# A one-core graph-and-attention layer: features in three products, clipped on ScalarE, transposed rows, x added in PSUM, a feed-forward end on 2 x 64 rows, 14 whole steps

## The chip, the core and the metric

The kernel runs on one core of a Trainium2 chip. A core has a matrix engine (TensorE, PE in the profile), a vector engine (VectorE, DVE), a scalar engine (ScalarE, ACT), GpSimd (POOL) and SyncE (SP), which here only issues transfers. Each works through its own queue in order, and semaphores tie the queues together. The metric is the device time of one launch in microseconds (us).

## What is computed

```python
xn = _layernorm(x)                                   # x: 128 x 768, fp32
x = x + gnn(xn, W1, a_src1, a_dst1, b1, W2, a_src2, a_dst2, b2, edges) + mix(xn, qkv_w, qkv_b, proj_w, proj_b, proj_mat)
x = x + ffn(_layernorm(x), in_weight, in_bias, out_weight)

# gnn: two graph attention layers over 4096 edges of 128 nodes; 8 heads of 768, elu, then one head of 768
h = (x @ W).reshape(n, H, C)
e = leaky_relu(alpha_s[src] + alpha_d[dst], 0.2); alpha = segment_softmax(e, dst)
out = segment_sum(h[src] * alpha, dst) + b
# mix: 12 heads of 64, 256 features each
feat(t) = relu(t @ proj_mat.T / sqrt(256)) + 1e-3
out = (feat(q) @ (feat(k).T @ v)) / (feat(q) @ feat(k).sum()) ; out @ proj_w.T + proj_b
# ffn: 768 -> 48 -> 768
h = gelu(x @ in_weight.T + in_bias); out = h @ out_weight
```

## The kernel before

All weights stream once from HBM in 120 loads of 128 x 768 fp32 (384 KB), one for each **step**: 6 steps for head 0, 18 for q, k and v, 42 for heads 1 to 7, 48 for layer 2 and 6 for the output projection. A step multiplies a 128 x 128 stationary tile by its 128 x 768 weights into one half of `acc`. Most steps are **split**: ScalarE rounds the weights to fp32r (`w_hi`, L321), VectorE takes the rest (`w_lo`, L505), and TensorE makes three fp32r passes of two 384-column matmuls each. A step in the list `WHOLE` is instead multiplied in fp32 straight from `raw` (two matmuls, four records in the trace), and then neither engine has to split it. Split steps run through 7 buffers and loads through 12; a raw buffer is loaded again when its `w_lo` is made (or, for a whole step, when it is multiplied).

Everything else is hung between the steps by hand: at step i each engine's queue gets the stages whose number is due. `HEAD_AT`, `BESIDE_AT` and `TAIL_AT` say how many steps behind the last one of a head each attention stage stands, `PAIR_STARTS` and `PAIR_AT` do so for the six pairs of mix heads. On ScalarE's queue the cast for step i+6 stands behind the stages of step i, on VectorE's the subtraction for step i+5. So a stage that waits holds back the casts behind it.

The places that the change touches:

- **Row of source scores** (`source_rows`, L751): a column broadcast to 128 x 128 times the identity, an fp32 matmul with two records.
- **Features** (`pair_features`, L774): for each pair four fp32 matmuls, the two heads of the pair on rows 0 to 63 and 64 to 127 of the array; then one instruction of VectorE, `max(z + eps, eps)` from PSUM (L580). `wk` is the PSUM tile shared by the features, the aggregations of the heads (L764) and the turns of q, k and ao (L643): its next user waits until the last one's reader is done.
- **Start**: 13 warming matmuls (L657), the norm of x, five small tiles `pick`, eight one-hot comparisons (`hot_run`, L473) and `xT_lo` (L500) on VectorE; then the count of edges on TensorE, then the split steps from step 5.
- **End**: the last matmuls (L832) fill `acc`; VectorE adds x for each half (L625) and takes statistics (L627); TensorE turns the halves (L651), ScalarE copies them (L435), TensorE makes the 48 hidden rows (L843), ScalarE copies them (L437), VectorE scales them by the row of 1/std (L632), ScalarE makes gelu (L440), TensorE the output in parts of 512 and 256 columns (L852), VectorE adds the residual (L635), SyncE stores.

## Time and profile before

| | us |
|---|---|
| median of three runs (185.26 to 186.33) | 185.48 |
| the profiled execution, own time | 185.34 |
| its span, first to last instruction | 183.6 |
| TensorE, weight loads, VectorE, ScalarE busy | 176.9, 162.2, 161.7, 139.2 |

The span lies 1.74 us under the time of the same execution. A matmul's end is modelled, so the busy time of TensorE is an upper figure; the distance between starts tells what one costs in a dense row.

### The profile page before, as it was taken

The page shows a single profiled execution, that of the slowest core. Times are in us where ns is not written, and L with a number is a line of the kernel's source. Part 1 is how long each engine was busy: PE and PEld are TensorE (multiplying, and loading weights), DVE is VectorE, ACT ScalarE, POOL GpSimd, SP SyncE. Part 2 cuts the span into 40 slices and gives each one's busy share as a digit, 9 for nine tenths or more (in the row PEclk, how much of TensorE's full clock was granted, in tenths as well). Part 3 has the DMA queues.
Part 4 walks back from the last instruction along what each step waited for, and adds up shares of the span by engine and source line. Part 5 has one row for each costly group of instructions (what it writes and reads, how often), then busy time and mean ns, then how long its engine had stood idle before and what let it go on. Part 6 is the DMA issues. An engine that isn't in the chain of part 4 may idle for free.

```text
span 183.6 us, 3074 instructions
## 1 busy us (share of the span) xinstructions
PE 176.9 (96%) x1069; PEld 162.2 (88%) x1069; DVE 161.7 (88%) x275; ACT 139.2 (76%) x245; POOL 3.4 (2%) x12
## 2 busy tenths in 40 slices
PE   6999999999999999999999999999999999999963
PEld 6759999899898988898978889998999999999841
DVE  7799995989799997999997999999989998997352
ACT  3449886979984569895968979999999885884530
POOL 4100000000000000000000000000000000000010
PEclk9999999999999999999999999999999999999998
DMA  6999999999978999799985797999989999900002
GB/s 185 368 365 405 401 360 395 402 397 406 403 274 306 372 309 393 278 389 308 352 310 232 240 361 277 335 394 345 392 287 295 333 391 408 381 9 0 0 0 86
DMA packets 20050, 55.75 MB, mean 304 GB/s; under 512 B 2698, under 2 KB 3338, under 8 KB 20036
## 3 DMA queue, kind: packets, MB, share of 16 engines
q1 hardware_dynamic: 19892, 55.38, 82.2%
q10 hardware_dynamic: 144, 0.20, 0.3%
q8 instruction: 8, 0.13, 0.3%
q14 instruction: 6, 0.05, 0.1%
HBM read 55.17 MB, written 0.39 MB: 303 GB/s over the span
## 4 chain that ended last, share of the span: by engine, by line
PE 74%; DVE 8%; ACT 7%; DMA 6%; issue 2%; SPq 0%; POOL 0%; DVEq 0%; ACTq 0%; POOLq 0%
PE acc L726 52%; DMA raw<-in_qkv_dram 6%; PE wk L764 5%; PE wk L774 3%; DVE w_lo L505 3%; PE small L788 3%; PE plane L657 3%; ACT w_hi L321 3%; DVE scratch L473 2%; ACT yt L373 2%; PE small L797 1%; PE plane L751 1%; PE small L843 1%; PE small L822 1%; PE acc L852 1%
## 5 line engine op out<-in xcount | busy, mean ns | idle before, releaser
L505 DVE TENSOR_TENSOR w_lo<-raw,w_hi 128x768 fp32r<-128x768 f32 x108 | 97.2, 952 | 3.7 <-ACT w_hi L321 3.2
L321 ACT CAST w_hi<-raw 128x768 fp32r<-128x768 f32 x108 | 89.1, 866 | 10.6 <-PE acc L726 5.2
L726 PE MATMUL acc<-w_hi,xT_hi 128*128 128x384 f32 x108 | 29.8, 357 | 0.0
L726 PE MATMUL acc<-w_lo,xT_hi 128*128 128x384 f32 x108 | 27.6, 336 | 0.0
L726 PE MATMUL acc<-w_hi,xT_lo 128*128 128x384 f32 x108 | 27.6, 336 | 0.0
L726 PE MATMUL acc<-w_hi,hid_hi 128*128 128x384 f32 x96 | 25.2, 343 | 0.0
L726 PE MATMUL acc<-w_hi,hid_lo 128*128 128x384 f32 x96 | 24.4, 335 | 0.0
L726 PE MATMUL acc<-w_lo,hid_hi 128*128 128x384 f32 x96 | 24.4, 335 | 0.0
L726 PEld LDWEIGHTS acc<-w_hi,xT_hi 128*128 128x128 f32 x108 | 18.2, 189 | 2.3 <-issue 2.0
L726 PEld LDWEIGHTS acc<-w_lo,xT_hi 128*128 128x128 f32 x108 | 19.5, 188 | 0.0
L726 PEld LDWEIGHTS acc<-w_hi,xT_lo 128*128 128x128 f32 x108 | 19.5, 188 | 0.0
L535 DVE CUSTOM_DVE_ANT_0 dump<-h,vecs 128x768 f32<-128x768 f32 x18 | 17.2, 958 | 1.5 <-ACT h L342 1.0
L726 PEld LDWEIGHTS acc<-w_lo,hid_hi 128*128 128x128 f32 x96 | 17.4, 188 | 0.0
L726 PEld LDWEIGHTS acc<-w_hi,hid_lo 128*128 128x128 f32 x96 | 17.4, 188 | 0.0
L726 PEld LDWEIGHTS acc<-w_hi,hid_hi 128*128 128x128 f32 x96 | 16.8, 188 | 0.2 <-issue 0.2
L726 PE MATMUL acc<-raw,xT 128*128 128x384 f32 x48 | 16.9, 487 | 0.0
L373 ACT ACTIVATE yt<-wk,b_sb 128x128 f32<-128x128 f32 x48 | 13.5, 410 | 0.2 <-PE wk L764 0.2
L764 PEld LDWEIGHTS wk<-attT,h 128*128 128x128 f32 x96 | 11.7, 191 | 1.7 <-ACT attT L364 0.9
L764 PE MATMUL wk<-attT,h 128*128 128x128 f32 x96 | 12.2, 277 | 0.4 <-DVE ao_lo L616 0.4
L726 PEld LDWEIGHTS acc<-raw,xT 128*128 128x128 f32 x48 | 8.6, 190 | 4.3
L566 DVE SCALAR_TENSOR_TENSOR hf<-et,yt 128x768 f32<-128x768 f32 x8 | 7.6, 953 | 1.0 <-ACT et L381 1.0
L349 ACT ACTIVATE score<-plane,alpha 128x128 f32<-128x128 f32 x9 | 3.4, 373 | 6.3 <-PE plane L751 6.3
(112 smaller groups left out, 192.8 us busy)
## 6 DMA issues: line engine op xcount, KB each, us to landing
raw<-in_w_dram SPq DMA_DIRECT2D x96, 384.0 KB, 6.3
raw<-in_qkv_dram SPq DMA_DIRECT2D x18, 384.0 KB, 9.0
vecs<-in_vectors_dram SPq DMA_DIRECT2D x9, 768.0 KB, 6.1
raw<-in_proj_dram SPq DMA_DIRECT2D x6, 384.0 KB, 6.3
out_dram<-yt SPq DMA_DIRECT2D x1, 256.0 KB, 2.1
x_sb<-in_x_dram ACTq DMA_DIRECT2D x1, 192.0 KB, 3.3
x_sb<-in_x_dram SPq DMA_DIRECT2D x1, 192.0 KB, 3.0
w_in_sb<-in_w_in_dram SPq DMA_DIRECT2D x1, 144.0 KB, 5.3
```

Source lines behind the costliest of these rows:

```text
L321: nc.scalar.copy(w_hi[:, n % PARTS, :], raw_of(s)).then_inc(hi_done, 1)
L349: nc.scalar.activation(score[:, :], plane[:, 0:P], ACT.Identity, bias=alpha[:, 1:2], scale=1.0).then_inc(score_ready, 1)
L373: last = nc.scalar.activation(yt[:, t * P:(t + 1) * P], block(wk, t), ACT.Identity, bias=b1_sb[:, c, t:t + 1], scale=1.0)
L473: nc.vector.tensor_tensor(hot[:, a, r * pairs:(r + 1) * pairs, :, :], column[:, :, :].unsqueeze(1).broadcast_to(like), ends_of_run.unsquee ...
L505: nc.vector.tensor_tensor(w_lo[:, n % PARTS, :], raw_of(s), w_hi[:, n % PARTS, :].bitcast(F32), ALU.subtract).then_inc(lo_done, 1)
L535: return nc.vector.tensor_tensor_reduce(out=dump[:, :], in0=h[:, c % 2, :], in1=vecs[:, a, :], scale=1.0, scalar=0.0, op0=ALU.mult, op1=AL ...
L566: nc.vector.scalar_tensor_tensor(out=hf[:, :], in0=et[:, :], scalar=1.0, in1=yt[:, :], op0=ALU.min, op1=ALU.max).then_inc(elu_ready, 1)
L657: nc.tensor.matmul(plane[:, 0:P], ident[:, :], ones[:, :], start=True, stop=True)
L726: last = nc.tensor.matmul(bank[:, a, 0:HALF], left, right[:, a * HALF:(a + 1) * HALF], start=opens and k == 0, stop=closes and k == len(pa ...
L764: last = nc.tensor.matmul(block(wk, t), h[:, c % 2, cols], attT[:, :], start=True, stop=True)
L774: last = nc.tensor.matmul(wk[:, h, m * MF:(m + 1) * MF], pm_sb[rows_, m * P:(m + 1) * P], qkT[rows_, t, :, :].rearrange("p a n -> p (a n)" ...
L788: last = nc.tensor.matmul(small[:, h * P:(h + 1) * P], feats[:, h, k_at:k_at + P], feats[:, h, q_at:q_at + P], start=(m == 0), stop=(m == 1))
```

## The change

- **14 whole steps** instead of 12; nine instead of seven of them lie behind step 4. All stage tables are new. 10 warming matmuls instead of 13.
- **Rows by transposition**: `source_rows` and the row of 1/std become transposes of the broadcast column.
- **Three-product features**: q and k are kept in two fp32r parts (in the still unused last blocks of `hid_hi` and `hid_lo`), and so is `proj_mat`; a pair's features are 12 fp32r matmuls. ScalarE writes relu of them to SBUF (`clip`), VectorE adds eps there.
- **x added in PSUM**: x in two fp32r parts times an fp32r identity (`keep_rows`, four matmuls) goes into the last `acc` group.
- **64-row end**: `w_in` and `w_out` are laid out so that the hidden rows stand twice, on partitions 0 to 47 and 64 to 111; the two output halves of 384 columns are then multiplied from rows 0 to 63 and 64 to 127. The low half gets its residual by an identity matmul and leaves by ScalarE's queue, the high half by VectorE and SyncE.

```diff
-WHOLE = (0, 1, 2, 3, 4, 38, 42, 48, 54, 57, 61, 65)
+WHOLE = (0, 1, 2, 3, 4, 25, 36, 40, 48, 49, 54, 60, 61, 63)
-WARM_START, WARM_END = 13, 0
+WARM_START = 10
-BESIDE_AT = dict(zip(STAGES, (1, 2, 7, 7, 8, 9, 9, 10, 12, 11, 13, 14, 16, 16, 19, 21)))
+BESIDE_AT = dict(zip(STAGES, (2, 3, 6, 6, 7, 8, 8, 9, 10, 10, 12, 12, 15, 16, 18, 19)))
-PAIR_STARTS = (30, 35, 45, 51, 57, 63)
-PAIR_AT = dict(zip("pair_features features pair_products keep_att pair_num divide".split(), (0, 0, 3, 3, 5, 5)))
+PAIR_STARTS = (30, 38, 43, 50, 55, 62)
+PAIR_AT = dict(zip("pair_features clip features pair_products keep_att pair_num divide".split(), (0, 1, 1, 4, 4, 6, 7)))
-HOT_BEFORE_LO, HOT_BEHIND_LO = 2, 6
+HOT_BEFORE_LO, HOT_BEHIND_LO = 6, 2
-COUNT_AT, COUNTED_AT, SCALED_AT = 4, 11, 17
-ROWS_AFTER, SMALLS_AFTER, VECS_AFTER, FIRST_VECS_AFTER = 7, 19, 14, 18
-ROW_SPLIT_AT, LOW_ROWS_AT = 4, 7
+COUNT_AT, COUNTED_AT, SCALED_AT = 4, 11, 21
+ROWS_AFTER, SMALLS_AFTER, VECS_AFTER, FIRST_VECS_AFTER = 9, 18, 12, 14
+ROW_SPLIT_AT, LOW_ROWS_AT = 2, 4
...
+            def clip(t):
+                act.wait_ge(feat_psum, t + 1)
+                if t:
+                    act.wait_ge(pair_att_psum, t)
+                nc.scalar.activation(feats, wk[:, :, :], ACT.Relu, scale=1.0).then_inc(clip_done, 1)
...
+            def turned_lo(n):
+                dve.wait_ge(qkT_ready, n + 1)
+                for a in range(2):
+                    last = nc.vector.tensor_tensor(qkT_lo[:, 3 * a:3 * a + 3, n, :], wk[:, a, 0:HALF].rearrange("p (t n) -> p t n", t=3),
+                                                   qkT_hi[:, 3 * a:3 * a + 3, n, :].bitcast(F32), ALU.subtract)
+                last.then_inc(qkT_lo_ready, 1)
...
             def features(t):
-                dve.wait_ge(feat_psum, t + 1)
-                if t:
-                    dve.wait_ge(num_psum, t)
-                nc.vector.tensor_scalar(feats, wk[:, :, :], FEATURE_EPS, FEATURE_EPS, ALU.add, ALU.max).then_inc(feat_ready, 1)
+                dve.wait_ge(clip_done, t + 1)
+                nc.vector.tensor_scalar(feats, feats, FEATURE_EPS, None, ALU.add).then_inc(feat_ready, 1)
...
-                nc.tensor.matmul(plane[:, 0:P], alpha[:, 0:1].broadcast_to([P, P]), ident[:, :],
-                                 start=True, stop=True).then_inc(row_psum, 1)
+                nc.tensor.transpose(plane[:, 0:P], alpha[:, 0:1].broadcast_to([P, P]), ident[:, :]).then_inc(row_psum, 1)
...
+                passes = [(pm_hi, qkT_hi), (pm_hi, qkT_lo), (pm_lo, qkT_hi)]
                 for m in range(2):
-                    for h in range(2):
-                        rows_ = slice(h * MD, (h + 1) * MD)
-                        last = nc.tensor.matmul(wk[:, h, m * MF:(m + 1) * MF], pm_sb[rows_, m * P:(m + 1) * P],
-                                                qkT[rows_, t, :, :].rearrange("p a n -> p (a n)"), start=True, stop=True)
+                    for k, (left, right) in enumerate(passes):
+                        for h in range(2):
+                            rows_ = slice(h * MD, (h + 1) * MD)
+                            last = nc.tensor.matmul(wk[:, h, m * MF:(m + 1) * MF], left[rows_, m * P:(m + 1) * P],
+                                                    right[rows_, t, :, :].rearrange("p a n -> p (a n)"),
+                                                    start=k == 0, stop=k == 2)
...
+            def keep_rows(part):
+                for a in range(2):
+                    nc.tensor.matmul(acc[G_OUT % 2][:, a, 0:HALF], ident_r[:, :], part[:, a * HALF:(a + 1) * HALF], start=False, stop=False)
...
             for a in range(2):
+                act.wait_ge(out_psum, a + 1)
+                nc.scalar.copy(hf[:, a * HALF:(a + 1) * HALF], acc[G_OUT % 2][:, a, 0:HALF]).then_inc(res_ready, 1)
...
-            for a, (c0, c1) in enumerate(OUT_PARTS):
-                nc.tensor.matmul(acc[1 - G_OUT % 2][:, a, 0:c1 - c0], f_hid[:, :], w_out_sb[:, c0:c1],
-                                 start=True, stop=True).then_inc(ffn2_psum, 1)
+            for a in range(2):
+                rows_ = slice(a * HALF_ROWS, (a + 1) * HALF_ROWS)
+                nc.tensor.matmul(acc[1 - G_OUT % 2][:, a, 0:HALF], f_hid[rows_, :], w_out_sb[rows_, :],
+                                 start=a == 1, stop=True).then_inc(ffn2_psum, 1)
```

**VectorE near the start.** `scratch<-column,endf` is a one-hot comparison, `row_parts` the low parts of the bias rows. Before:

```order
L473 TENSOR_TENSOR scratch<-column,endf 128x1024
L500 TENSOR_TENSOR xT_lo<-xT,xT_hi 128x768 [waits xT_hi_ready]
L473 TENSOR_TENSOR scratch<-column,endf 128x1024 x6
L505 TENSOR_TENSOR w_lo<-raw,w_hi 128x768 [waits hi_done] x7
L529 TENSOR_TENSOR row_parts<-row_sb,row_parts 32x768 [waits row_hi_ready,rows_landed]
L505 TENSOR_TENSOR w_lo<-raw,w_hi 128x768 [waits hi_done] x4
```

Now:

```order
L495 TENSOR_TENSOR scratch<-column,endf 128x1024 x5
L531 TENSOR_TENSOR xT_lo<-xT,xT_hi 128x768 [waits xT_hi_ready]
L495 TENSOR_TENSOR scratch<-column,endf 128x1024 x2
L536 TENSOR_TENSOR w_lo<-raw,w_hi 128x768 [waits hi_done] x4
L571 TENSOR_TENSOR row_parts<-row_sb,row_parts 32x768 [waits row_hi_ready,rows_landed]
L536 TENSOR_TENSOR w_lo<-raw,w_hi 128x768 [waits hi_done] x7
```

The row parts stand behind four subtractions instead of seven; on ScalarE's queue their cast stands behind three casts instead of five, and their load behind 10 loads instead of 8.

**ScalarE beside the heads.** `att` is an attention matrix, `attT` its transpose, `yt` a head with its bias. Before (head 1, about step 39 to 42):

```order
L358 ACTIVATE att<-score,columns 128x128 [waits rden_ready]
L321 CAST w_hi<-raw 128x768 [waits step_done,raw_landed9]
L364 COPY attT<-plane 128x128 [waits agg_psum,attT_psum]
L321 CAST w_hi<-raw 128x768 [waits step_done,raw_landed10]
L321 CAST w_hi<-raw 128x768 [waits step_done,raw_landed11]
L349 ACTIVATE score<-plane,alpha 128x128 [waits att_ready,alpha_ready,row_psum]
L342 COPY h<-acc 128x768 [waits agg_psum,step_done]
L373 ACTIVATE yt<-wk,b_sb 128x128 [waits elu_ready,agg_psum]
```

Now:

```order
L371 ACTIVATE att<-score,columns 128x128 [waits rden_ready]
L333 CAST w_hi<-raw 128x768 [waits step_done,raw_landed8]
L377 COPY attT<-plane 128x128 [waits agg_psum,attT_psum]
L409 ACTIVATE scratch<-wk 128x1024 [waits pair_att_psum,feat_psum]
L333 CAST w_hi<-raw 128x768 [waits step_done,raw_landed9]
L333 CAST w_hi<-raw 128x768 [waits step_done,raw_landed10]
L386 ACTIVATE yt<-wk,b_sb 128x128 [waits elu_ready,agg_psum]
```

The clip of a pair (L409) is new between the heads' stages, and it is what frees `wk` for the aggregation behind it.

**ScalarE at the end.** Before:

```order
L364 COPY attT<-plane 128x128 [waits agg_psum,attT_psum]
L432 ACT_TABLE_LOAD
L432 ACTIVATE mrec<-ident 128x1
L435 COPY et<-wk 128x384 [waits x2T_psum] x2
L437 COPY score<-small 48x128 [waits ffn1_psum]
L440 ACTIVATE f_hid<-expo,b_in_sb 48x128 [waits ffn_clear,f_pre_ready]
```

Now:

```order
L377 COPY attT<-plane 128x128 [waits agg_psum,attT_psum]
L457 ACT_TABLE_LOAD
L457 ACTIVATE mrec<-ident 128x1
L460 COPY hf<-acc 128x384 [waits out_psum] x2
L463 COPY et<-wk 128x384 [waits x2T_psum] x2
L465 COPY score<-plane 128x128 [waits rstd_row_psum]
L467 ACTIVATE f_hid<-expo,b_in_sb 128x128 [waits f_pre_ready]
L469 COPY yt<-acc 128x384 [waits ffn2_psum]
```

Both halves of `hf` now come off ScalarE, and the statistics no longer share an engine with them.

## Rows read from the trace of the kernel before

**Rows 1.** The page, part 1: busy time, share of the span, instructions.
```profile
PE 176.9 (96%) x1069; PEld 162.2 (88%) x1069; DVE 161.7 (88%) x275; ACT 139.2 (76%) x245; POOL 3.4 (2%) x12
```

**Rows 2.** The chain that ended last: start, us, engine, tile, line, records.
```profile
37.19 0.22 PE plane L751 x2
...
41.95 0.11 PE plane L756
...
44.64 3.15 PE acc L726 x18
47.78 1.06 PE wk L774 x8
48.85 3.34 PE acc L726 x18
...
65.06 1.29 PE acc L726 x4
...
166.38 0.34 PE acc L695 x2
```

**Rows 3.** The same chain, its end.
```profile
173.47 0.66 PE acc L832 x2
...
174.15 0.57 DVE hf L625
...
174.74 0.56 DVE stats L627
175.30 0.47 DVE hf L625
...
175.81 0.55 PE wk L651 x3
176.36 1.45 PE small L843 x12
...
177.84 0.27 ACT score L437
...
178.90 1.14 PE acc L852 x2
...
180.06 0.69 DVE yt L635
180.75 0.33 DVEq L99
```

**Rows 4.** Start in order of time: start, us, engine, line, operation.
```profile
13.54 6.17 DVE L505 TENSOR_TENSOR w_lo<-raw,w_hi 128x768 fp32r<-128x768 f32 x7
...
14.27 1.81 ACT L321 CAST w_hi<-raw 128x768 fp32r<-128x768 f32 x2 [0.17 <-DMA raw<-in_qkv_dram]
...
15.74 0.59 PE L726 MATMUL acc<-w_hi,xT_hi 128*128 128x384 f32 x2
...
15.98 0.83 ACT L398 CAST row_parts<-row_sb 128x768 fp32r<-128x768 f32 x1
...
19.74 0.95 DVE L529 TENSOR_TENSOR row_parts<-row_sb,row_parts 32x768 fp32r<-32x768 f32 x1
```

**Rows 5.** Groups by line: busy us, mean ns of one, idle before.
```profile
L373 ACT ACTIVATE yt<-wk,b_sb 128x128 f32<-128x128 f32 x48 | 13.5, 410 | 0.2 <-PE wk L764 0.2
...
L381 ACT ACTIVATE et<-yt,columns 128x768 f32<-128x768 f32 x8 | 8.0, 1006 | 0.0
...
L580 DVE TENSOR_SCALAR scratch<-wk 128x1024 f32<-128x1024 f32 x6 | 7.3, 1216 | 0.0
...
L435 ACT COPY et<-wk 128x384 f32<-128x384 f32 x2 | 1.0, 479 | 1.7 <-PE wk L651 1.7
...
L523 DVE TENSOR_SCALAR pm_sb<-pm_sb 128x256 f32<-128x256 f32 x1 | 0.3, 287 | 0.0
```

**Rows 6.** Steps 36 to 65, then 66 to 89: length, busy us (instructions), clock, DMA.
```profile
56.50:107.20 50.70, 50.70 (x312) 44.21 (x310) 47.34 (x95) 38.80 (x81) 0.00 (x0) 1.00 0.89 318
107.20:140.00 32.80, 32.45 (x207) 31.73 (x206) 31.72 (x51) 32.50 (x62) 0.00 (x0) 1.00 0.94 337
```

More of the change, by code:

```diff
@@ L149, in build_gps_layer @@
         pair_att = sb("pair_att", [P, 2, P])
+        ident_r = sb("ident_r", [P, P], F32R)
         alpha = sb("alpha", [P, 2])
@@ L157, in build_gps_layer @@
         mrec = sb("mrec", [P, 2])
-        f_sum, f_pre = score[0:HID, :], expo[0:HID, :]
+        rstd_row, f_pre = score, expo
+        x_hi, x_lo = (part[:, :, :].rearrange("p t n -> p (t n)") for part in (xT_hi, xT_lo))
+        w_cent = qk[:, :].rearrange("p (t c) -> p t c", t=TB)
         masked = weight = score
@@ L598, in _ @@
                     scaled()
+                    settled()
+                for n, g in enumerate((G_Q, G_K)):
+                    if i == LAST[g] + QK_LOW:
+                        turned_lo(n)
                 if i == FIRST[G_V]:
@@ L644, in turn @@
                 return last
-            def turn_halves(tile, ready, done):
-                for a in range(2):
-                    pe.wait_ge(ready, a + 1)
-                    for t in range(3 * a, 3 * a + 3):
-                        last = nc.tensor.transpose(block(wk, t), tile[:, t * P:(t + 1) * P], ident[:, :])
-                    last.then_inc(done, 1)
             def keep_warm(n):
@@ L827, in _ @@
                     turn(ao).then_inc(aoT_psum, 1)
+            keep_rows(x_lo)
             pe.wait_ge(attT_ready, HEADS + 1)
@@ L834, in _ @@
                 last.then_inc(out_psum, 1)
-            keep_warm(WARM_END)
-            take_wk(x2T_ready, 2)
-            turn_halves(hf, res_ready, x2T_psum)
-            pe.wait_ge(centred, 1)
+            pe.wait_ge(*wk_left[0])
+            for a in range(2):
+                pe.wait_ge(res_ready, a + 1)
+                for t in range(3 * a, 3 * a + 3):
+                    last = nc.tensor.transpose(block(wk, t), hf[:, t * P:(t + 1) * P], ident[:, :])
+                last.then_inc(x2T_psum, 1)
+            pe.wait_ge(centred, 2)
             for t in range(TB):
```

150 lines of the change are left out of this document (90 added, 60 removed).

## The prediction

> **What bounds the kernel now.** I read the page's busy times first, then the chain that ended last, then the busy time of each stage, then the start and the end in order of time. TensorE is busy 96% of the span, VectorE 88%, ScalarE 76% [rows 1]. The busy share of TensorE alone would prove little, as ends are modelled, so the chain has to show whether its rows stand close: a split step takes 1.05 us (three in 3.15), a whole step 1.29, and both recur at these lengths all along [rows 2]. Between step 36 and step 65 TensorE never idles, and in the stage of 32.8 us behind that only for 0.35 us [rows 6]. So the time is TensorE's own list of work from about 7.5 us to 173.5 us, and behind it the chain of the end, in which the engines wait for each other [rows 3]. ScalarE is the one to watch: 38.8 of 50.7 us busy beside the heads, then 32.5 of 32.8 [rows 6]. It has room only in the first of the two.
>
> The sum is made against the profiled execution, 185.34 us; the median of the runs shown is 185.48, so what I get is 0.1 us low at most.
>
> **TensorE's list, part by part.**
>
> Rows of source scores: two records in 0.22 us become one transpose, for which the turned attention's 0.11 stands [rows 2]. Nine of them: -1.0 us.
>
> Whole steps: two more, each 1.29 - 1.05 = 0.24 us longer on TensorE [rows 2]: +0.5. They spare ScalarE a cast and VectorE a subtraction each, which is worth nothing directly where neither ends last.
>
> Features: now 1.06 us in the chain, and the three steps behind take 3.34 instead of 3.15 [rows 2], so a block costs about 1.25. A record of a whole step covers 384 columns in 1.29/4 = 0.322 us, so one of 256 columns would take 0.215, and eight in a row 1.72. The block is shorter, so the two heads of a pair run side by side: 4 x 0.215 = 0.86. The other 0.4 is switching into and out of the 64-row form. An fp32r matmul of 384 columns takes 1.05/6 = 0.175, so one of 256 columns about 0.117 (an estimate, pro rata). Twelve of them, the two heads of a pair side by side, are 6 x 0.117 = 0.70, and with 0.4 of switching 1.10: -0.15 a block. The ends: without any switching, as neighbours are fp32r too, 0.70, so -0.55; with no overlap of the two heads 12 x 0.117 + 0.4 = 1.80, so +0.55. Six blocks: -0.9, between -3.3 and +3.3. I take -0.9, since the same two heads alternate on the same halves of the array as in the row of now.
>
> x in PSUM: four fp32r matmuls of 384 columns; two such cost 0.34 [rows 2]: +0.7, all of it ahead of the last matmuls.
>
> The sum of the list: -1.0 + 0.5 - 0.9 + 0.7 = **-0.7 us**.
>
> **What lies beside it.** Clip: an ACTIVATE of 1024 columns. From 410 ns for 128 and 1006 for 768 [rows 5] the line leads to about 1.25; it is between 1.0 and 1.5. Six of them, 7.5 us, go to ScalarE, less 1.7 for the two casts (0.83 to 0.87 each, as [rows 4] has two in 1.81 with a wait). Five clips fall between step 36 and 65 or just ahead, where ScalarE has 11.9 us idle [rows 6]; one cast goes too, so the stage takes them. Behind step 65 no clip is added. VectorE's part falls from 1.22 us to something between 0.29 (256 columns in SBUF) and 1.22 [rows 5]; it gains twice 1.1 for the low parts of q and k, 0.95 for x_lo, and loses two subtractions: about even. What is queued behind a late clip: on ScalarE the casts, on VectorE (which waits for the clip with the eps instruction) the subtractions, and on TensorE the next user of wk. The closest pairs in the new tables are an aggregation at step 41 and features at 43, and again 53 and 55: two steps, 2.1 us, for a bias stage of about 1.7 us (48 ACTIVATEs in 13.5) [rows 5]. Before, three steps lay between. So it holds with 0.4 us to spare, if ScalarE is not late.
>
> VectorE is the busier of the two over the span (88% against 76%), but ScalarE is the fuller one in the stage behind step 65 [rows 1, 6]; the second rival below prices the case in which the move costs time. A rule of the Trainium skill speaks for that rival: ScalarE: Activation LUTs, rules for kernel authors, gives relu to VectorE and not to ScalarE. By this rule the move is a loss, and the sum would be the second rival's; by the rows ScalarE has the room and the sum stands.
>
> Start: three fewer warming matmuls end before the norm of x is ready anyway, so nothing is gained. The comparisons and xT_lo are the same work in another order. But the bias rows are now loaded behind 10 weight loads and not 8, while ScalarE's cast of them stands behind three casts and not five. The cast ran at 15.98 us without waiting, with two casts just ahead [rows 4]; loads arrive a little over 1 us apart there, so rows land some 2 us later than before and ScalarE waits for them from about 14 to 15.4 us. The subtraction for step 9 then is done at about 19.9 us, where it was done near 18.0 (four more of the seven in 6.17 us stood behind it till 19.7); TensorE, at 15.74 + 4 x 1.05 = 19.9, wants it then [rows 4]. VectorE also gets the low parts of q and k (2.2 us) up to step 20. So where there was 1.9 us of slack there is next to none until step 30: it costs between 0 and 2 us. I take +0.5 for all new waits, here and at wk.
>
> **The end.** Before, from the first half at 174.15: add, statistics, add (0.57, 0.56, 0.47), turns 0.55, hidden rows 1.45, and the copy starts at 177.84, 3.69 us on [rows 3]. Now ScalarE copies a half in 0.48 [rows 5] and the second half waits only for its own matmuls, 0.66 behind the first [rows 3]: both are there at 1.16 instead of 1.62, the turned halves are copied by 2.2 instead of 2.7, the hidden rows are 0.5 earlier, and a transpose of 0.11 stands behind them, so the copy starts about 0.4 us earlier. The output was 1.14 + 0.02 + 0.69 + 0.33 = 2.18 us from gelu to the last add [rows 3]; now both halves of 384 columns run side by side: 2 x 0.32 for the matmuls, 0.3 until the reader sees them (1.14 less the records' 2 x 0.43), and one add of 0.57: 1.53. That is -0.65. The store is as long as before. Together **-1.05 us**; if the two halves do not overlap, 0.65 of it goes. The 0.7 of added matmuls stands in the list already.
>
> **The sum.** 185.34 - 0.7 - 1.05 + 0.5 = **184.1 us**, 0.7% less.
>
> **Rivals.**
>
> First, the margins of the start and of wk hold fully, and the switching around the features shrinks as well: no waits (-0.5) and another 0.2 us a block: 182.4. For it: the chain shows three steps at 3.15 when nothing switches [rows 2]. Against it: the slack of [rows 4] is used up.
>
> Second, ScalarE takes over. It was full for 32.8 us behind step 65 [rows 6] with hardly any loss, so it enters that stage at its limit; if the clips leave it 2 us late there, or the hand-over of wk at steps 43 and 55 costs 0.5 us each beside 1 us at the start, the waits are 2.0 to 2.5 and the time is 185.6 to 186.1: no change. It decides from the point where ScalarE's idle time between step 36 and 65 falls to nothing: 11.9 us less 5 x 1.25 leaves 5.6, and a part of its idle time is forced on it, as it must wait for transposes that stand late in TensorE's list. That is likely enough to weigh.
>
> Third, **slower**: the two heads' fp32r matmuls do not run side by side, though the fp32 ones of now do. Then each block is 1.80 us instead of 1.10, 4.2 us in all, and the time is 184.1 + 4.2 = 188.3. It decides from 0.125 us a matmul (12 x 0.125 + 0.4 = 1.9). Nothing in the trace shows fp32r on half the rows. With half such a loss, 0.3 us a block, it would be 186.
>
> Fourth, the change isn't felt: the list and waits cancel, as the features gain nothing (+0.9) and waits are 0.8: 185.3.
>
> **How the numbers follow.** Forecast 184.1 (its own range 183.4 to 184.8): 0.47. Quicker, 182.4: 0.17. ScalarE or the start in the way, 185.6 to 186.1: 0.16. Slower by features: 0.08. Cancelling out: 0.12. The range leaves out the features' whole loss and the last of the first rival: 182.3 to 186.3. A difference of 0.5% (0.93 us) is about what a measurement of this kernel can tell from none. Faster than that means below 184.55: most of the forecast (0.43) and the first rival (0.17): 0.60. Slower, above 186.4: the third and a tail of the second, 0.12. The rest, 0.28, is the same.
>
> **What would show it.** Right: features with twelve records in about 0.7 us, starts in pairs; nine single transposes; ScalarE with some 5 us idle between step 36 and 65; from the last matmuls' first half to the last instruction about 1 us less. Wrong: TensorE idle at steps 9 to 24 behind w_lo or w_hi; waits of features or aggregations for yt or the clip; feature records evenly 0.11 us or more apart; a clock below full speed at the start, as 10 warming matmuls end earlier.

## The result and the profile after

The changed kernel takes 186.15 us (median of 20 runs, 185.55 to 186.47) where the kernel before takes 185.5 (20 runs, 184.97 to 186.33): a ratio of 1.0025, 95% interval 1.0015 to 1.0036. It is slower by about 0.5 us (0.0025 x 185.5), where 1.2 less was forecast. The time lies inside the range (182.3 to 186.3), but near its upper end, and is closest to the second rival (185.6 to 186.1).

The profiled execution took 185.55 us with a span of 183.6: the quickest of the 20, and the same span as before's. So two things are to be explained: why this trace shows no gain, and why the median stands 0.6 above it. First the page's busy times:

```profile
PE 175.4 (96%) x1079; PEld 160.8 (88%) x1079; DVE 158.7 (86%) x276; ACT 145.8 (79%) x255; POOL 4.2 (2%) x13
```

TensorE is busy for 1.5 us less than in [rows 1], ScalarE for 6.6 more. The chain that ended last (start, us, engine, tile, line, records), which answers to [rows 2]:

```profile
55.11 0.11 PE plane L788
55.22 1.29 PE acc L763 x4
...
68.12 0.90 PE wk L813 x9
69.02 1.25 PE acc L763 x6
...
112.86 0.99 ACT et L394
113.85 0.30 ACT att L371
...
114.19 0.33 PE plane L792
...
123.15 0.39 ACT att L371
...
123.58 0.33 PE plane L792
...
173.24 0.70 PE acc L847 x4
173.93 1.29 PE acc L882 x4
```

The parts of TensorE's list are as priced: a source row 0.11, a whole step 1.29, a features block 0.90 with 1.25 for the step behind it (1.10 in all, less 1.05 for the step), x in PSUM 0.70.

Behind step 24 the chain of the kernel before left TensorE once until the end, in layer 2, and [rows 2] does not show it: it ran on ScalarE from 112.0 us and on VectorE from 124.9, and TensorE waited 0.35 us for it at an aggregation at 126.99.

```profile
112.27 1.42 ACT yt L373 x5
...
124.04 0.84 ACT et L381
...
124.90 0.96 DVE hf L566
...
125.88 0.97 DVE ao_lo L616
```

So between these points ScalarE's queue, and not TensorE's list, set the time of the kernel before, if only by 0.35 us: by this chain, work taken off TensorE alone gives nothing there. Now the chain leaves TensorE twice in layer 2: TensorE waits to turn an attention matrix (`att`, L371), which stands on ScalarE's queue behind an exponential (`et`, L394). The waits of TensorE by line and releaser (us in total, times, longest):

```profile
PE plane L792 <- ACT att L371: 1.6, 2, 0.9
...
PE wk L688 <- ACT qk L435: 0.2, 1, 0.2
```

The stages of [rows 6] in this kernel (length, busy us of PE, PEld, DVE, ACT, POOL with instructions, clock, DMA share, GB/s); the first is steps 36 to 65, the second 66 to 89:

```profile
55.02:107.44 52.42, 52.42 (x347) 46.10 (x346) 46.41 (x97) 45.62 (x90) 0.00 (x0) 1.00 0.89 312
107.44:139.64 32.20, 30.61 (x192) 29.93 (x191) 30.75 (x50) 31.24 (x60) 0.00 (x0) 1.00 0.92 347
```

Beside the heads ScalarE keeps 6.8 us idle and TensorE never waits: the clips fit there. Behind step 65 ScalarE is idle for 1.0 us of 32.2, and TensorE for 1.6. The two rows also show that the new tables moved work of TensorE from the second stage to the first. Steps 36 to 65 take 1.7 us more than before (52.42 for 50.70). Steps 66 to 89 have 1.8 us less work of TensorE (30.61 for 32.45), but are only 0.6 shorter (32.20 for 32.80). So the work was paid for in full where it went, and given back by a third where it came from.

The start, ScalarE in order of time (start, us, line, operation, idle before and what ended it):

```profile
15.52 0.84 ACT L423 CAST row_parts<-row_sb 128x768 fp32r<-128x768 f32 x1 [1.39 <-DMA row_sb<-in_rows_dram]
...
23.55 0.84 ACT L333 CAST w_hi<-raw 128x768 fp32r<-128x768 f32 x1 [1.35 <-DMA raw<-in_qkv_dram]
24.55 0.84 ACT L333 CAST w_hi<-raw 128x768 fp32r<-128x768 f32 x1 [0.16 <-DMA raw<-in_qkv_dram]
25.29 0.79 ACT L435 COPY qk<-acc 128x768 f32<-128x768 f32 x1
```

ScalarE waits for the bias rows till 15.52, as forecast (15.4). Then, at 23.55, it waits for a weight load: the first vectors are now loaded behind 14 loads and not 18, ahead of that load. The copy of q (L435) stands behind the late casts, and the turn of q on TensorE behind the copy.

The end, in order of time, which answers to [rows 3]:

```profile
173.77 1.45 PE L882 MATMUL acc<-h,attT 128*128 128x384 f32 x4
...
174.61 0.48 ACT L460 COPY hf<-acc 128x384 f32<-128x384 f32 x1 [0.61 <-PE acc L882]
...
178.14 0.27 ACT L465 COPY score<-plane 128x128 f32<-128x128 f32 x1 [1.29 <-PE plane L901]
...
178.83 0.40 ACT L467 ACTIVATE f_hid<-expo,b_in_sb 128x128 f32<-128x128 f32 x1 [0.43 <-DVE expo L679]
...
180.27 0.56 DVE L681 TENSOR_TENSOR yt<-acc,hf 128x384 f32<-128x384 f32 x1 [1.48 <-PE acc L907]
180.74 0.39 ACTq L471 DMA_DIRECT2D out_dram<-yt  x1
```

From the first half's reader to the end of the span are 9.0 us (183.6 - 174.61), before 9.45 (183.6 - 174.15): 0.47 won, where 1.05 was forecast. The 0.70 of `keep_rows` is paid ahead of that.

**The balance of the two traces.** The first step starts 0.18 later. From there to step 119 before took 164.70 us and after 164.29. TensorE's idle time in this stretch grew from 0.56 us (0.21 at the turn of k, 0.35 at an aggregation in layer 2) to 1.77 (0.18 at the turn of q, 0.94 and 0.65 at the two transposes), so +1.2. The rest is 1.6 shorter: the priced parts make -1.0 + 0.5 - 0.9 = -1.4, and other small pieces 0.2 more. Together -0.4, as seen. Then +0.70 for x and -0.47 for the end: 0.18 - 0.4 + 0.7 - 0.47 is nothing.

Two more sums separate the medians. The time outside the span is 1.96 us on the mean of the 20 runs, where the kernel before has 1.75. And most of the 20 have a longer span than the profiled one (183.6; the longest 184.5). Only that one was profiled, so why is not shown; but the wait at the turn of q, 0.2 here, is 0.6 to 1.5 in the profiles of five kernels below that have the same start (turn_later 1.2, dve_clip 0.6, x_dve 1.3, att_first 1.1, beside_old 1.5) and missing in a sixth (scores_first).

### The profile page after: what moved, and what is told of

It is laid out like the page before. It is cut to its first block, busy times and chain, and to the rows that moved or that the text cites. A ratio compares the mean times of both kernels' runs of the same rounds, so it can differ in the third digit from the quotient of the medians.

```text
span 183.6 us, 3107 instructions
## 1 busy us (share of the span) xinstructions
PE 175.4 (96%) x1079; PEld 160.8 (88%) x1079; DVE 158.7 (86%) x276; ACT 145.8 (79%) x255; POOL 4.2 (2%) x13
## 4 chain that ended last, share of the span: by engine, by line
PE 84%; DMA 7%; ACT 3%; issue 2%; DVE 1%; POOL 0%; ACTq 0%; DVEq 0%
PE acc L763 64%; PE wk L800 6%; DMA raw<-in_qkv_dram 6%; PE wk L813 3%; PE small L828 3%; DMA x_sb<-in_x_dram 2%; PE small L837 1%; PE plane L792 1%; PE small L896 1%; PE wk L688 1%; PE acc L882 1%; PE small L871 1%; PE wk L890 1%; ACT et L394 1%; PE acc L732 1%
## 5 line engine op out<-in xcount | busy, mean ns | idle before, releaser
L536 DVE TENSOR_TENSOR w_lo<-raw,w_hi 128x768 fp32r<-128x768 f32 x106 | 95.8, 951 | 3.5 <-ACT w_hi L333 3.0
L333 ACT CAST w_hi<-raw 128x768 fp32r<-128x768 f32 x106 | 86.5, 851 | 10.0 <-PE acc L763 4.4
L763 PE MATMUL acc<-w_hi,xT_lo 128*128 128x384 f32 x104 | 26.6, 336 | 0.0
L763 PE MATMUL acc<-w_lo,xT_hi 128*128 128x384 f32 x104 | 26.5, 336 | 0.0
L763 PE MATMUL acc<-raw,xT 128*128 128x384 f32 x56 | 19.5, 488 | 0.0
L763 PEld LDWEIGHTS acc<-w_hi,xT_hi 128*128 128x128 f32 x104 | 17.3, 189 | 1.5 <-issue 0.4
L577 DVE CUSTOM_DVE_ANT_0 row_sb<-h,vecs 128x768 f32<-128x768 f32 x18 | 17.2, 956 | 1.5 <-ACT h L355 1.0
L763 PEld LDWEIGHTS acc<-raw,xT 128*128 128x128 f32 x56 | 10.1, 190 | 5.5
L355 ACT COPY h<-acc 128x768 f32<-128x768 f32 x9 | 7.5, 829 | 1.2 <-PE acc L763 1.2
L398 ACT ACTIVATE hid_hi<-hf,columns 128x768 fp32r<-128x768 f32 x8 | 7.6, 952 | 0.5 <-DVE hf L608 0.4
```

Source lines behind the costliest of these rows:

```text
L333: nc.scalar.copy(w_hi[:, n % PARTS, :], raw_of(s)).then_inc(hi_done, 1)
L355: nc.scalar.copy(halves(h[:, c % 2, :]), blocks(acc[g % 2])).then_inc(h_ready, 1)
L398: nc.scalar.activation(hid_hi[:, c * TB:(c + 1) * TB, :].rearrange("p t n -> p (t n)"), hf[:, :], ACT.Identity, bias=minus_one[:, 0:1], sc ...
L536: nc.vector.tensor_tensor(w_lo[:, n % PARTS, :], raw_of(s), w_hi[:, n % PARTS, :].bitcast(F32), ALU.subtract).then_inc(lo_done, 1)
L577: return nc.vector.tensor_tensor_reduce(out=row_sb[:, :], in0=h[:, c % 2, :], in1=vecs[:, a, :], scale=1.0, scalar=0.0, op0=ALU.mult, op1= ...
L763: last = nc.tensor.matmul(bank[:, a, 0:HALF], left, right[:, a * HALF:(a + 1) * HALF], start=opens and k == 0, stop=closes and k == len(pa ...
```

## The experiments

The theory after the result: TensorE's list is as short as forecast, and the saving is given back at a few waits, each behind one engine that has no slack there, and at an end that is shorter by less than what x in PSUM adds. The rivals: ScalarE is simply full, so that any order gives the same; or a part of the change costs time by itself. Ratios are to the kernel before, with 95% intervals.

### The waits in layer 2

**turn_later**, the changed kernel with the transposes of heads 6 and 7 one step later:

```diff
+LATE_FROM = 6
+LATE_AT = dict(BESIDE_AT, turn_att=11)
...
```

> The changed kernel, but for heads 6 and 7 the transpose of the attention matrix stands at 11 steps behind the head's last step instead of 10 (before it stood at 12). Theory A (TensorE waits for ScalarE's late attention matrices at two transposes, 1.3 and 1.0 us of block length at 114.2 and 123.6 us where 0.1 is the work): both waits go, and about 1.7 us with them if nothing else is late next; ratio to the kernel before 0.993 to 0.997, profile near 182. Rival B (TensorE's list does not set the time, the weights' way through ScalarE and VectorE does): the wait moves to the aggregation or the next split step, and the ratio stays 1.001 to 1.004.

185.78 us, 1.0011 (0.9987 to 1.0034). The first wait is gone and the second 0.4, but another of 0.4 stands at the aggregation behind it (where the kernel before waits 0.35), and the turn of q waits 1.2. Steps 66 to 89 take 31.8 us for 32.2. The time is not told apart from the changed kernel's ratio.

**scores_first**, another order within a step (`add_scores` first on ScalarE, `row` first on TensorE):

```diff
-                for name, c in stages_at(i):
+                for name, c in sorted(stages_at(i), key=lambda e: e[0] != "add_scores"):
...
-                for name, c in stages_at(i):
+                for name, c in sorted(stages_at(i), key=lambda e: e[0] != "row"):
```

> The changed kernel with one order changed: where one step has both the bias stage of a head (1.7 us on ScalarE, waiting for the aggregation) and the score stage of the next head, the scores go first, and on TensorE the row of source scores goes ahead of the aggregation. Theory O (order): the attention matrix is late at the transposes because the score chain starts behind the bias stage; both waits (0.9 and 0.6 us) go and the ratio falls by 0.006 to 0.009 from 1.0025. Rival L (load): ScalarE is simply full in layer 2, the bias stage is late instead, and the wait moves to the next user of wk: the ratio falls by less than 0.003.

186.07 us, 1.0022 (0.9998 to 1.0046): the waits are 0.88 and 0.48. The order of the scores isn't the cause. The changed kernel's ScalarE shows what stands ahead of `att` instead:

```profile
112.12 0.90 ACT L333 CAST w_hi<-raw 128x768 fp32r<-128x768 f32 x1
112.86 0.99 ACT L394 ACTIVATE et<-yt,columns 128x768 f32<-128x768 f32 x1
113.69 0.45 ACT L371 ACTIVATE att<-score,columns 128x128 f32<-128x128 f32 x1
```

No idle time is between them, and `et` belongs to the head before, whose stages are taken first in each step. Before, the two stood in this order too (16 and 10 steps behind their heads), but the transpose came two steps behind `att` and not one.

**att_first** puts `att` ahead of everything else of its step:

```diff
-                for name, c in stages_at(i):
+                for name, c in sorted(stages_at(i), key=lambda e: e[0] != "scale_att"):
```

> After, with one order changed on ScalarE's queue: within an iteration the attention matrix of the newer head (att, L371) is taken ahead of everything of the older head, its exponential (et, 1.0 us) among it. Theory A (the two waits of TensorE at the attention transposes behind step 66, 0.94 and 0.64 us, come from the exponential standing ahead of att on a full ScalarE): both waits fall under 0.2, nothing larger comes in their place, median 184.3 to 184.8, ratio to before 0.994 to 0.997. Theory B (ScalarE is the bound of that stage and whatever is put first makes something else late): the waits move to a split step or to the aggregation, median 185.5 to 186.2. If the waits stay at 0.9 and 0.6 where they are, both fall.

186.03 us, 1.0012 (0.9996 to 1.0028). The first wait (0.94) falls to 0.13; the second stays, at 0.66, and the turn of q took 1.1:

```profile
PE wk L688 <- ACT qk L435: 1.1, 1, 1.1
PE plane L792 <- ACT att L371: 0.7, 1, 0.7
```

Half of the theory holds: the order made the first wait. Between steps 66 and 90 this gives 0.2 us (32.00 for 32.20), so most came back elsewhere in the stage.

**beside_old**, before's table for heads 1 to 7 (transpose at 12, aggregation at 13):

```diff
-BESIDE_AT = dict(zip(STAGES, (2, 3, 6, 6, 7, 8, 8, 9, 10, 10, 12, 12, 15, 16, 18, 19)))
+BESIDE_AT = dict(zip(STAGES, (1, 2, 7, 7, 8, 9, 9, 10, 12, 11, 13, 14, 16, 16, 19, 21)))
```

> After, with the table of stages for heads 1 to 7 as before (transposes of attention 12 steps behind a head, not 10; aggregation 13, exponential 16). Theory A (the new table moved the transposes two steps earlier and so used up their slack): the waits at the attention transposes behind step 66 vanish; median 184.6 to 185.2, unless the hand-over of wk between aggregations and features, which this table does not respect, costs as much: then waits of 0.3 to 1 us appear at the features or aggregations between steps 36 and 65 and the median is 185.5 to 187. Theory B (ScalarE is simply full there): the waits stay near 1.5 us in all, median 186.

188.82 us, 1.0170 (1.0147 to 1.0194). The transposes wait no more, and the next user of `wk` does:

```profile
PE wk L813 <- ACT yt L386: 2.7, 3, 1.0
...
PE wk L688 <- ACT yt L386: 0.9, 1, 0.9
```

The three waits of the first line stand at steps 43, 55 and 62; this is the hand-over that the prediction named at steps 43 and 55. The moved tables avoid it, and the transposes paid for that.

**late7_x**, att_first_start_x (below) with head 7's transpose at 12, its copy at 11, aggregation and bias at 13:

```diff
+LATE_FROM = 7
+LATE_AT = dict(BESIDE_AT, turn_att=12, turned_att=11, aggregate=13, add_b1=13)
...
```

> att_first_start_x (ratio 0.9971; one wait of 0.70 us left at the attention transpose of head 7, at 121.75) with that one head's transpose at 12 steps instead of 10, its copy at 11, its aggregation and bias at 13. Theory T (the table's two steps are that wait, as nothing else of ScalarE is late there): the wait falls under 0.1 and nothing above 0.3 follows; median 184.4 to 184.7, ratio 0.993 to 0.995. Theory B (ScalarE is full, whatever is moved): another wait of 0.5 or more appears at the turn of the attention output (wk is then held by head 7) or at the aggregation; 185.0 to 185.4.

185.22 us, 0.9980 (0.9956 to 1.0004), against 0.9971 for the kernel it was made from. The wait went to the aggregation, which now stands behind ScalarE's copy of that matrix:

```profile
PE wk L796 <- ACT attT L379: 0.8, 1, 0.8
```

and the split steps at 135.1 and 138.6 us start 0.16 and 0.25 late. So in this stage moving one wait makes the next: the rival of the full ScalarE holds for what is left of these waits.

### The start

**vecs18**, the first vectors behind 18 loads again:

```diff
-ROWS_AFTER, SMALLS_AFTER, VECS_AFTER, FIRST_VECS_AFTER = 9, 18, 12, 14
+ROWS_AFTER, SMALLS_AFTER, VECS_AFTER, FIRST_VECS_AFTER = 9, 18, 12, 18
```

> The changed kernel with the first pair of score vectors (768 KB) loaded behind load 18 again, not behind load 14. Theory S (start): these 768 KB ahead of loads 15 and 16 make two casts wait, the copy of q stands behind them on ScalarE, and TensorE's turn of q waits for it, 0.2 to 1.3 us from run to run. Then the copy of q comes at about 23.7 us, the wait at the turn is under 0.2 us, and the ratio to the kernel before is 0.996 to 0.999. If the scores of head 0 are late instead, VectorE waits at step 17 and TensorE behind it: 1.002 or more.

185.79 us, 1.0009 (0.9985 to 1.0032), not told apart from the changed kernel. A wait of 0.3 stands at the turn of k (33.4 us) instead of that of q. **both** is vecs18 and scores_first together:

> Both of the last two edits together. If the waits of the start and of layer 2 are all that was lost, their gains add up: ratio 0.989 to 0.993, about 184 us. If one wait hides the other, no better than the better of the two alone.

185.67 us, 1.0003 (0.9975 to 1.0032): the two edits don't add up to a gain that can be told. Step 9, at 20.35 us, starts 0.41 late behind `w_lo`, the margin that the prediction had found used up. **att_first_start_x** has before's places for the bias rows as well, att_first's order, and x added by VectorE (x_dve, below):

```diff
-ROWS_AFTER, SMALLS_AFTER, VECS_AFTER, FIRST_VECS_AFTER = 9, 18, 12, 14
-ROW_SPLIT_AT, LOW_ROWS_AT = 2, 4
+ROWS_AFTER, SMALLS_AFTER, VECS_AFTER, FIRST_VECS_AFTER = 7, 19, 12, 18
+ROW_SPLIT_AT, LOW_ROWS_AT = 4, 7
```

> att_first, and with it before's places for the loads of the bias rows, small vectors and first vectors (behind loads 7, 19, 18) and for their splitting (steps 4 and 7), and x added by VectorE at the end as before. Theory A: the three sources of loss add up, so att_first less 0.3 to 0.5 for the start (turn of q 0.2 to 1.2 of wait in various runs) and less 0.3 for x: 183.6 to 184.2, ratio 0.990 to 0.994. If the losses hide each other (whoever is late first), it is not below att_first by more than 0.3: about 184.5. The start's part is seen at the start of step 24: 38.3 instead of 38.7.

185.13 us, 0.9971 (0.9955 to 0.9986). Step 24 starts at 38.74, where att_first had 39.53. With the order, the start's places and x altered, the changed kernel is 1.0 us quicker (0.0054 x 185.5), and the intervals don't touch: so much of its loss lay there. But 184.1 isn't reached.

### The end

**x_dve**, x added by VectorE as before, and no `keep_rows`:

```diff
-                act.wait_ge(out_psum, a + 1)
-                nc.scalar.copy(hf[:, a * HALF:(a + 1) * HALF], acc[G_OUT % 2][:, a, 0:HALF]).then_inc(res_ready, 1)
...
+                dve.wait_ge(out_psum, a + 1)
+                nc.vector.tensor_tensor(hf[:, cols], acc[G_OUT % 2][:, a, 0:HALF], x_sb[:, cols], ALU.add).then_inc(res_ready, 1)
...
-                    keep_rows(x_hi)
...
-            keep_rows(x_lo)
```

> The changed kernel without x in PSUM: no identity matmuls, no parts of x; VectorE adds x to each half as before, the rest of the new end stays. If x in PSUM pays as I forecast, taking it out costs: 0.7 us less of matmuls, but about 0.5 us more for the add, statistics, add on one engine: ratio 1.001 to 1.003. If the copies on ScalarE give back less (the profile of the changed kernel shows the copy of the 1/std row 3.53 us behind the first half and not 3.3), it is faster by 0.2 to 0.6 us: ratio 0.999 to 1.001.

186.11 us, 1.0020 (0.9998 to 1.0042); its turn of q took 1.3, which hides the part. In the traces the last matmuls are 10.2 us (184.4 - 174.21) from the end, in the changed kernel 9.8 + 0.7 = 10.5: x in PSUM costs 0.3 net. **both_x_dve** says the same in pairs: both is 1.0003, and with x_dve it is 0.9988 (0.9965 to 1.0012), 185.42 us; 0.3 us, inside the intervals.

> Both edits, and x added by VectorE instead of in PSUM. From the profiles, the end takes 10.5 us from the first identity matmul in the changed kernel and 10.2 us from the last matmuls without them, so this should be 0.3 us below the kernel with both edits, ratio lower by 0.001 to 0.003. If x in PSUM pays as I forecast it is higher by 0.001 or more.

**rows_end** takes the kernel before, its tables and features, with rows by transposition and the new end with x on VectorE:

> The kernel before with rows by transposition and the new end (hidden rows standing twice, output halves from 64 rows each, row of 1/std by transposition, low half out by ScalarE's queue), but x added by VectorE and everything before the end by before's tables; of the start it has after's order of the five small tiles and 10 warming matmuls. Rows alone measured 0.9957. Theory E (the new end is worth 0.6 to 0.9 without x in PSUM): 184.1 to 184.4, ratio 0.991 to 0.9925. If the end is only worth what the traces of after showed net of x (0.2 to 0.5): 184.5 to 184.8, 0.993 to 0.995.

184.69 us, 0.9948 (0.9929 to 0.9968), against 0.9957 (0.9937 to 0.9977) for the rows alone (below). So the new end is worth 0.2 us or nothing, where 0.6 to 0.9 was expected. From the last matmuls to the end of the span it has 10.16 us and before 10.30. Its end in order of time:

```profile
173.39 0.56 DVE L650 TENSOR_TENSOR hf<-acc,x_sb 128x384 f32<-128x384 f32 x1 [2.56 <-PE acc L853]
...
175.43 1.67 PE L867 MATMUL small<-et,qk 128*128 128x128 f32 x12
...
177.25 0.27 ACT L453 COPY score<-plane 128x128 f32<-128x128 f32 x1 [1.13 <-PE plane L872]
...
177.94 0.40 ACT L455 ACTIVATE f_hid<-expo,b_in_sb 128x128 f32<-128x128 f32 x1 [0.43 <-DVE expo L657]
...
179.38 0.56 DVE L659 TENSOR_TENSOR yt<-acc,hf 128x384 f32<-128x384 f32 x1 [1.48 <-PE acc L878]
```

From gelu to the end of the last add it takes 2.00 us, before 2.63 (178.45 to 180.06 + 1.02): -0.63, as forecast. But the copy starts 3.86 behind the first add (before 3.69 [rows 3]), since the copy now waits for the transposed row of 1/std, which stands behind the hidden rows; gelu comes 0.08 later behind it; and from the last add to the end are 2.76 us instead of 2.52. In sum -0.14.

### The features

**dve_clip**, the changed kernel with one instruction of VectorE that clips from PSUM, as before:

```diff
-                dve.wait_ge(clip_done, t + 1)
-                nc.vector.tensor_scalar(feats, feats, FEATURE_EPS, None, ALU.add).then_inc(feat_ready, 1)
+                dve.wait_ge(feat_psum, t + 1)
+                if t:
+                    dve.wait_ge(num_psum, t)
+                nc.vector.tensor_scalar(feats, wk[:, :, :], FEATURE_EPS, FEATURE_EPS, ALU.add, ALU.max).then_inc(feat_ready, 1)
...
-                take_wk(clip_done, t + 1)
+                take_wk(feat_ready, t + 1)
```

> The changed kernel with the features clipped and raised by VectorE in one instruction from PSUM, as before; ScalarE's six clips of 1.04 us are gone, all tables stay. Theory A1 (the clips make ScalarE late): the two waits at the transposes shrink by a half or more, and the time by 1 to 1.8 us: ratio 0.992 to 0.997. Theory A2 (the tables alone make them late, as the transposes stand two steps earlier): the waits stay within 0.5 us, ratio 1.000 to 1.004. Third: VectorE, with 1.2 us instead of 0.7 a pair, becomes late, ratio over 1.005.

188.48 us, 1.0157 (1.0128 to 1.0185). The waits in layer 2 are the same (1.6 in two), so the clips don't make them; new is the hand-over of `wk`, where three aggregations wait for VectorE:

```profile
PE wk L802 <- DVE scratch L622: 1.9, 3, 1.0
```

**rows_only**, the kernel before with one edit:

```diff
-                nc.tensor.matmul(plane[:, 0:P], alpha[:, 0:1].broadcast_to([P, P]), ident[:, :],
-                                 start=True, stop=True).then_inc(row_psum, 1)
+                nc.tensor.transpose(plane[:, 0:P], alpha[:, 0:1].broadcast_to([P, P]), ident[:, :]).then_inc(row_psum, 1)
```

> The kernel before with nothing but the rows of source scores made by transposes. If TensorE's list sets the time, nine times 0.11 us go: ratio 0.995 (0.994 to 0.997). If each saved tenth is given back at the next wait (rival B), 0.998 to 1.000.

185.00 us, 0.9957 (0.9937 to 0.9977): 0.8 us. Steps 0 to 119 take 163.77 us for 164.70. So nearly all of what these rows save comes back as time.

**before_rows_products** adds the three products, with before's tables and VectorE's clip:

> The kernel before with two parts of the change: rows by transposition (measured alone: ratio 0.9957) and the three-product features of TensorE, but clipped by one VectorE instruction from PSUM as before, and with before's tables, start and end. q, k and the projection are split into two fp32r parts as in after. My price for the products is 0.15 us a block, so list -0.9 more: 184.1, ratio 0.9925. If the products cost more elsewhere than they give (VectorE has 2.2 us more for the low parts of q and k near steps 21 and 30, and the features from PSUM take 1.22 us before wk is free), it is 185.0 or above, the same as rows alone. Features block in the chain: 1.10 us in both cases.

185.44 us, 0.9987 (0.9972 to 1.0003): more than for the rows alone, though the intervals overlap. Each block saves 0.15 to 0.2 us, but TensorE waits 0.8 for k's turn and 0.5 for head 0's attention. The next expectation supposes that ScalarE waited for the projection; the trace shows no such wait. Its cast (0.41 us, at 32.73) stands ahead of the copy of k with no idle time before it, and what ScalarE waited for before that were weight loads (1.2 and 0.6 us). **rows_products_21** makes the parts of the projection later:

```diff
-COUNT_AT, COUNTED_AT, SCALED_AT = 4, 11, 17
+COUNT_AT, COUNTED_AT, SCALED_AT = 4, 11, 21
```

> before_rows_products (ratio 0.9987; TensorE waited 0.8 us for the turn of k at 32.7 us and 0.6 us for head 0's attention at 42.2) with the two parts of the projection made at step 21 instead of 17, one number. Theory L (at 17 ScalarE waits in its queue for the projection, which is loaded behind load 19, and so the copy of k and its casts come late): the 0.8 falls under 0.3 and the 0.6 with it or by half; median 184.3 to 184.8, ratio 0.993 to 0.995. If VectorE's 2.2 us for the low parts of q and k are what is late: the waits stay, 185.4.

185.72 us, 1.0005 (0.9985 to 1.0025). No wait at k's turn in this profile, and no gain in the median. In its trace VectorE shows what is late for head 0:

```profile
37.81 1.02 DVE L537 TENSOR_TENSOR hid_lo<-wk,hid_hi 128x384 fp32r<-128x384 f32 x2
...
39.70 0.42 DVE L531 SCALAR_TENSOR_TENSOR pm_lo<-pm_sb,pm_hi 128x256 fp32r<-128x256 f32 x1
...
40.91 0.28 DVE L564 SCALAR_TENSOR_TENSOR expo<-score 128x128 f32<-128x128 f32 x1
```

(`hid_lo` holds k's low parts; the last row is the attention's first step, at 39.04 in rows_only, whose first step began 0.6 earlier.) **rows_end_products** is this and rows_end together:

> Both together: rows by transposition, products with their parts at step 21, the new end with x added by VectorE, features clipped by VectorE from PSUM, before's tables. If the parts add up: rows_products_21 less 0.6 to 0.9: 183.6 to 184.0 under theory L and E, ratio 0.989 to 0.992. If the products give nothing net, the same as rows_end.

185.32 us, 0.9970 (0.9945 to 0.9995), no better than rows_end; its profile waits 0.7 at that attention (TensorE's next start comes 0.84 late) and 1.4 at k's turn. **low_later** puts both pieces behind head 0's attention:

```diff
-QK_LOW = 3
-COUNT_AT, COUNTED_AT, SCALED_AT = 4, 11, 21
+QK_LOW = (3, 6)
+COUNT_AT, COUNTED_AT, SCALED_AT = 4, 11, 24
...
```

> rows_end_products (0.9970; waits of 1.36 us at the turn of k in its profile and 0.84 at the first attention transpose), with the low parts of k on VectorE at step 23 instead of 20 and the two parts of the projection at 24, so both stand behind the first head's attention. Theory L (these instructions are what is late): the wait of 0.84 falls under 0.2; by step 119 the list is 1.0 shorter than that of rows_end (163.9 us from step 0), so 162.9 to 163.3; median 183.6 to 184.0, ratio 0.989 to 0.991. If w_lo runs short instead, as VectorE has no slack until step 30: waits at split steps between 24 and 30, and a median of 184.6 to 185.2.

184.34 us, 0.9936 (0.9914 to 0.9959), the lowest of all. The wait at that attention is gone, 0.25 stands at the aggregation behind it, and k's turn waits 0.80. From step 30 to step 114 it takes 118.3 us and rows_end 119.3: the products save 1.0, as forecast. From step 18 to 30 it takes 1.0 more, at these waits and the work around them. So its difference to rows_end (0.3 us, intervals overlapping) isn't shown to be the products' gain.

**low_later_clip** moves the clip to ScalarE, with products and numerators a step later as in the changed kernel:

```diff
-PAIR_AT = dict(zip("pair_features features pair_products keep_att pair_num divide".split(), (0, 0, 3, 3, 5, 5)))
+PAIR_AT = dict(zip("pair_features clip features pair_products keep_att pair_num divide".split(), (0, 1, 1, 4, 4, 6, 7)))
...
```

> low_later with the features clipped on ScalarE and eps added on VectorE, as in after, one step later each, and the products and numerators one step later as in after. By the move's own arithmetic (1.04 us to ScalarE, 0.53 off VectorE, ScalarE idle 11.9 of 50.7 us there) it is the same within 0.2 us. By the second rival (ScalarE gets in the way) it is slower by 0.5 to 2.5 us, and the waits are at the features or aggregations for yt (wk) or the clip, between steps 36 and 66.

191.34 us, 1.0280 (1.0246 to 1.0315), 7.0 us more than low_later. Nearly 3 us are one stall: pair 1's products (L823) wait for pair 0's quotient on VectorE (L620).

```profile
PE small L823 <- DVE scratch L620: 2.8, 1, 2.8
...
PE wk L795 <- ACT scratch L409: 0.7, 2, 0.3
```

VectorE's queue shows what stood ahead of that quotient:

```profile
60.91 0.69 DVE L614 TENSOR_SCALAR scratch<-scratch 128x1024 f32<-128x1024 f32 x1 [2.22 <-ACT scratch L409]
...
65.01 0.29 DVE L620 TENSOR_TENSOR scratch<-small,mrec 128x128 f32<-128x128 f32 x1
```

The eps instruction of pair 1 (L614) stands a step ahead of the division, and VectorE was idle for 2.2 us in front of it, until ScalarE had made the clip. So two moves meet in the stall: a clip that comes late, and a division that stands behind its reader. In the whole trace VectorE waits 5.8 us for clips, in the changed kernel 0.2; TensorE itself waits 0.7 for them. Behind the stall TensorE's clock was halved for about 3 us (last section). So with these tables ScalarE does come late with the clips, as the second rival had it for the changed kernel; what the clip costs by itself the run doesn't say.

## Why the prediction was wrong

- **"So the time is TensorE's own list of work from about 7.5 us to 173.5 us"**: right for most of it, as taking 0.93 us off the list took 0.8 off the time (rows_only), and not for layer 2 from 112.0 to 126.9 us, where the chain of the kernel before runs on ScalarE and VectorE. The prediction saw that ScalarE was full there, and still priced the list as one sum. In the changed kernel this stage has 1.8 us less work of TensorE and is 0.6 shorter.
- **Rows, whole steps, features, x in PSUM**: right, each term: -0.93 for -1.0, 1.29 a step, a block of 1.10, 0.70. The pairs of heads do run side by side in fp32r, so the third rival fell. TensorE, one features block (two records are one pair):

```profile
68.39 0.28 PE L813 MATMUL wk<-hid_hi,pm_lo 64*128 64x256 f32 x2
68.51 0.28 PE L813 MATMUL wk<-hid_hi,pm_hi 64*128 64x256 f32 x2
68.63 0.28 PE L813 MATMUL wk<-hid_lo,pm_hi 64*128 64x256 f32 x2
```

  A pair every 0.117 us, as estimated.
- **"I take +0.5 for all new waits"**: the step that failed first. In the trace they are 1.2, with 0.18 more for a later first step, and five of six other profiles with the same start have another 0.4 to 1.3 at the turn of q. The prediction watched `wk` and the split parts. It had priced the `w_lo` margin (0.41 came true in both), but not what is queued behind a late cast: the copy of q, and so the turn. And it compared the tables only at `wk`: that the transposes moved from two steps behind `att` to one, into the stage where [rows 6] shows ScalarE full, stood in them.
- **"Behind step 65 no clip is added", so ScalarE takes it**: its first half is right (dve_clip has the same two waits without clips on ScalarE); the conclusion isn't, as the slack between `att` and its transpose was taken instead. The second rival had the size and the place "ScalarE late behind step 65"; its cause, clips that leave ScalarE late, is not what the changed kernel shows.
- **"Together -1.05 us" at the end**: mis-sized. The output part was right (-0.65 forecast, -0.63). The copy came 0.16 earlier, not 0.4. The turned halves were copied 0.49 earlier, as forecast, but the hidden rows ended only 0.27 earlier and not 0.5: now they end 1.14 us behind the second turned half's copy, before 0.92. The transpose of 0.11 behind them was in the sum. Gelu is 0.08 later, and "the store is as long as before" was 0.24 too low. Measured -0.47. With x in PSUM charged (0.70) the new end costs 0.2 us; with x on VectorE it gives 0.14 in the trace.
- **Nothing was forecast outside the span**, where 0.2 us was lost.

By the rules for kernel authors in ScalarE: Activation LUTs of the Trainium skill, relu belongs on VectorE. By the single instruction the traces don't bear that out: the clip of 128 x 1024 fp32 values from PSUM takes 1.05 us on ScalarE and 1.22 on VectorE (there with eps; behind ScalarE's clip VectorE needs another 0.69 for it). In the changed kernel following the rule costs 1.3% (1.0157 to 1.0025), with three waits of TensorE for VectorE's clip, 1.9 us in all; in low_later, whose tables are before's, the opposite move costs 3%. What the relu's place alone is worth, no run shows.

**What stays open.** Why the time outside the span differs: 1.74 to 1.76 us in before, rows_only, low_later and rows_end_products, 1.82 in rows_end, 1.96 in the changed kernel, 2.06 with x_dve, 2.11 in both kernels of before with products and the old end. It is constant to some hundredths for nearly every kernel (in dve_clip it goes from 1.7 to 2.0) and follows no part alone. Why the same start waits 0.2 us in one profile and 1.5 in another: the loads land at different times, and nothing here shows what sets that. Why att_first leaves TensorE 0.6 us less idle in layer 2 (0.97 for 1.59) and shortens the stage by only 0.2. And whether some table gives the changed kernel all of its shorter list; none tried did.

## What to carry to other kernels

Follow the chain of the kernel before through every stage, and price a shorter list of one engine only where the chain is on that engine. Then ask, for every row that a table moves, how many steps now lie between producer and consumer, and on which engine's full stretch: a microsecond off TensorE's work came back as two waits of under one. Work that is added beside the list (low parts of a split) is cheap or dear by its place in the queue; put it behind the next item that TensorE waits for, not ahead. And try the parts one by one: one line of this change gave 0.4% and the whole lost 0.25%.

## What the runs showed of the hardware

In low_later_clip, after a stretch in which TensorE was busy for 0.68 of 3.4 us, it was granted half of its clock, 1.2 GHz instead of 2.4, for about 3 us (length, busy us, clock, DMA):

```profile
62.00:65.40 3.40, 0.68 (x4) 0.36 (x3) 3.30 (x11) 1.12 (x2) 0.00 (x0) 0.93 0.68 233
65.40:68.50 3.10, 3.05 (x13) 3.08 (x14) 2.00 (x5) 1.37 (x3) 0.00 (x0) 0.53 0.80 272
```

By an estimate from the second row the stall of 2.8 us cost 1.5 more (3.1 us x 0.47). Of the six executions of low_later_clip, the one with a mean granted clock of 0.997 took 189.45 us, and the five with 0.986 to 0.990 took 190.8 to 192.4. A wait of 1.5 us at the turn of q in beside_old, with TensorE busy for 1.47 of 3 us, left the clock at full:

```profile
25.00:28.00 3.00, 1.47 (x10) 1.15 (x9) 2.25 (x5) 2.56 (x4) 0.00 (x0) 1.00 1.06 332
```

A kernel's time also has a part outside its span that differs between versions by up to 0.37 us (1.74 to 2.11) with no instruction in the trace to show for it, about as much as a part of this change is worth.
